# Mixed graph stack over eight dense adjacencies: a fourth column slot for a rows buffer, and the order of refills, fillers and the head

## What was changed

The separate buffer `hm` goes (it now is the first half of `stat`) and the columns get a fourth slot beside the two for turned copies. The refills are queued ahead of the loads of units 4 and 5, and the loads of later strips are put in pairs. Strips are placed anew: one fewer before group 15, the same list for all batches from group 15 on. Stores of turned copies are issued behind both copies; the order behind the MEAN layer is another. In the head, U is loaded with 16 rows to a partition, transposed into full banks and copied by VectorE and ScalarE, two banks each; a first sigmoid runs ahead; the norm of x is moved ahead and cut in two, and the norms behind the K product come directly behind their rows. The semaphore names that go with it are left out.

```diff
-NAT, COL, TURNED = 6, 3, 2
+NAT, COL, TURNED = 6, 4, 2
 HEAD_COL = COL + TURNED
 TILES_AHEAD = NAT // 2
 UNITS, STRIPS = 32, 16
...
 FOLLOW = {
-    MEAN: [("fold", 0, 11), ("rows", 0, 12), ("norm", 0, 12), ("fold", 1, 15), ("strip", 0, 15), ("rows", 1, 15),
-           ("turn", 0, 15), ("product", 2, 15), ("msg", 0, 15), ("logits", 0, 15), ("self", 0, 15), ("norm", 1, 15),
-           ("vector", 0, 15), ("turn", 1, 18), ("msg", 1, 19), ("product", 1, 19), ("self", 1, 19)],
+    MEAN: [("fold", 0, 11), ("rows", 0, 12), ("norm", 0, 12), ("fold", 1, 15), ("product", 2, 15), ("rows", 1, 15),
+           ("strip", 0, 15), ("turn", 0, 15), ("stores", 0, 15), ("product", 1, 15), ("adds", 0, 15), ("msg", 0, 15),
+           ("logits", 0, 15), ("self", 0, 15), ("norm", 1, 15), ("mults", 0, 15), ("turn", 1, 18), ("msg", 1, 19),
+           ("self", 1, 19)],
     CONV0: [("relu", 0, 11), ("msg", 0, 12), ("self", 0, 15), ("relu", 1, 15), ("msg", 1, 17), ("self", 1, 18)],
...
-STRIP_AT = [-8, -1, 8, 15, 21, 25, 28, 32, 36, 39, 43, 46, 50, 54, 57, 61]
-SECOND_STRIP_AT = [-1, 5, 15, 20, 23, 27, 30, 33, 37, 40, 43, 47, 50, 54, 57, 61]
-IN_FOLLOW, SECOND_IN_FOLLOW = 3, 2
-XNORM_AT, SECOND_XNORM_AT = (-13, 28), (2, 28)
+STRIP_AT = [-11, 5, 15, 21, 24, 28, 31, 34, 38, 41, 44, 47, 51, 54, 57, 60]
+SECOND_STRIP_AT = [-1, 5] + STRIP_AT[2:]
+IN_FOLLOW = 2
+XNORM_AT = (1, 28)
 LAST_KPROD_AT = 67
 COEF_AT = 67
...
-    head = [("sums", 0, 0), ("turned", 0, 0), ("sums", 0, 1), ("turned", 0, 1), ("uturn",)]
-    for u in range(UNITS):
-        if u > 1:
-            head += [("sums", 0, u), ("turned", 0, u)]
-        if u > 0:
-            head += [("add", 0, u - 1), ("sim", 0, u - 1), ("mult", 0, u - 1)]
-        if u == 2:
-            head.append(("xnorm", 0, 0))
+    head = [("turned", 0, 0), ("sums", 0, 0), ("uturn",), ("xnorm", 0, 0), ("xscale", 0, 0)]
+    for u in range(1, UNITS):
+        head += [("sums", 0, u), ("turned", 0, u), ("add", 0, u - 1), ("sim", 0, u - 1), ("mult", 0, u - 1)]
+        if u == 8:
+            head.append(("xnorm", 0, 1))
         if u == 9:
-            head += [("weights",), ("xnorm", 0, 1)]
+            head.append(("weights",))
+        if u == 11:
+            head.append(("xscale", 0, 1))
         done = u - 1 - HEAD_LAG
         if done >= 0 and done % 2 == 0:
             head.append(("kprod", 0, done // 2))
     head += [("add", 0, UNITS - 1), ("sim", 0, UNITS - 1), ("mult", 0, UNITS - 1), ("coef", 0)]
     head += [("kprod", 0, i) for i in range(STRIPS) if 2 * i + 1 + HEAD_LAG > UNITS - 1]
-    head += [(name, 0, K_PRODUCT, g) for name in ("fold", "rows", "norm") for g in range(2)]
+    head += [("fold", 0, K_PRODUCT, g) for g in range(2)]
+    head += [(name, 0, K_PRODUCT, g) for g in range(2) for name in ("rows", "norm")]
...
-                if name in ("strip", "logits", "vector", "product"):
+                if name in ("strip", "stores", "logits", "adds", "mults", "product"):
                     if k < batches:
-                        to += {"strip": both("turned", k, follows), "logits": both("sim", k, follows),
-                               "vector": both("add", k, follows) + both("mult", k, follows),
+                        to += {"strip": both("turned", k, follows), "stores": both("store", k, follows),
+                               "logits": both("sim", k, follows),
+                               "adds": both("add", k, follows), "mults": both("mult", k, follows),
                                "product": [("kprod", k, follows - g)]}[name]
...
                     to.append((name, b, p + 1 if name in ("msg", "self") else p, g))
         if k < batches:
             for g in range(2):
-                behind[first + (XNORM_AT if b else SECOND_XNORM_AT)[g]].append(("xnorm", k, g))
+                behind[first + XNORM_AT[g]] += [("xnorm", k, g), ("xscale", k, g)]
             for i, at in enumerate(STRIP_AT if b else SECOND_STRIP_AT):
                 behind[first + at - 1] += both("sums", k, i)
                 if i != follows:
-                    behind[first + at] += both("turned", k, i)
+                    behind[first + at] += both("turned", k, i) + both("store", k, i)
                     behind[first + at + 2] += both("add", k, i) + both("sim", k, i) + both("mult", k, i)
...
     for u in range(UNITS):
         order += [("col", 0, u), ("nat", 0, u)]
-        if u == 1:
+        if u == 0:
             order.append(("x", 0))
         if 4 <= u < 10:
...
             break
-        order += [("x", k), ("col", k, 0), ("nat", k, 0), ("col", k, 1), ("nat", k, 1), ("col", k, 2), ("nat", k, 2),
-                  ("nat", k, 3)]
-        order += fills[:2] + [("nat", k, 4), ("nat", k, 5)] + fills[2:4] + [("col", k, 3), ("col", k, 4)] + fills[4:]
-        order += outs[:1] + [("col", k, 5), ("col", k, 6)] + outs[1:] + [("nat", k, 6), ("nat", k, 7)]
-        for u in range(7, UNITS, 2):
-            order += [(name, k, n) for name, n in (("col", u), ("col", u + 1), ("nat", u + 1), ("nat", u + 2))
-                      if n < UNITS]
+        order += [("x", k)] + [(name, k, u) for u in range(4) for name in ("col", "nat")]
+        order += fills + outs[:1] + [("nat", k, 4), ("nat", k, 5), ("col", k, 4), ("col", k, 5)] + outs[1:]
+        for u in range(6, UNITS, 2):
+            order += [(name, k, n) for name in ("col", "nat") for n in (u, u + 1)]
     return order + [("out", batches - 1, g) for g in range(2)]
 
...
         xb = sb("xb", [P, 3, T, C])
         hk = sb("hk", [P, T, C])
-        hm = sb("hm", [P, T, C])
         stat = sb("stat", [P, 2, T, C])
+
+        hm = stat[:, 0, :, :]
...
 
         def u_bank(j):
-            return (kacc[0], kacc[1], pacc[0], pacc[1])[j]
+
+            return (kacc[0], kacc[1], pacc[0], pacc[1])[j][:, :].bitcast(F16).rearrange("c (t p) -> c t p", p=P)
+
+        def u_from(j):
+            return u_bank(j)
+
+        def u_to(j):
+
+            return uT[:, j // 2, :].rearrange("c (p t) -> c t p", t=T)[:, (j % 2) * H:(j % 2 + 1) * H, :]
 
         def rows_of(k, u):
...
         def _(act):
-            act.dma_start(uraw, U.rearrange("(t p) r -> p t r", p=P)).then_inc(u_loaded, 16)
+            act.dma_start(uraw, U.rearrange("(p t) r -> p t r", t=T)).then_inc(u_loaded, 16)
+
+            act.wait_ge(ident_steps, 2)
+            nc.scalar.activation(wcol[:, :], ident[:, 0:1], ACT.Sigmoid).then_inc(table_loaded, 1)
             for step in steps:
                 name = step[0]
                 if name == "uturn":
-                    for n, j in enumerate((0, 2, 3, 1)):
+                    for n, j in ((1, 1), (3, 3)):
                         act.wait_ge(u_turned, n + 1)
-                        act.wait_ge(uT_low, n + 1)
-                        nc.scalar.activation(uT[C:2 * C, j // 2, (j % 2) * PAIR:(j % 2 + 1) * PAIR],
-                                             u_bank(j)[0:4 * R, :].bitcast(F16), ACT.Copy).then_inc(uT_high, 1)
+                        nc.scalar.activation(u_to(j), u_from(j), ACT.Copy).then_inc(uT_odd, 1)
                 elif name == "weights":
                     act.wait_ge(weights_turned, 1)
...
                     nc.scalar.activation(to, unit_pair(k, u)[:, :], ACT.Copy).then_inc(turned_ready, 1)
-                    if k:
-                        act.wait_ge(turned_ready, n + 1)
-                        act.dma_start(turned[k, u // 2, :, (u % 2) * PAIR:(u % 2 + 1) * PAIR], wt[:, u % TURNED, :])\
-                            .then_inc(wt_stored[u % TURNED], 16)
+                elif name == "store":
+                    _, k, u = step
+                    act.wait_ge(turned_ready, k * UNITS + u + 1)
+                    act.dma_start(turned[k, u // 2, :, (u % 2) * PAIR:(u % 2 + 1) * PAIR], wt[:, u % TURNED, :])\
+                        .then_inc(wt_stored[u % TURNED], 16)
                 elif name == "sim":
                     _, k, u = step
...
+            dve.wait_ge(ident_steps, 2)
+            nc.vector.tensor_copy(identh, ident[:, :]).then_inc(u_split, 1)
             dve.wait_ge(u_loaded, 16)
             for s, kinds in ((0, "hlhl"), (1, "hhll")):
                 for j, kind in enumerate(kinds):
...
             def wide(v):
                 return v.unsqueeze(2).to_broadcast([P, H, C])
 
-            def layernorm(xc, hc):
-                s0, s1, s2, s3, s4 = (small[:, j, :] for j in range(5))
+            def center(xc, hc):
+
+                s0 = small[:, 0, :]
                 then(nc.vector.tensor_reduce(s0, xc, AX.X, ALU.add))
                 then(nc.vector.scalar_tensor_tensor(hc, wide(s0), -1.0 / C, xc, ALU.mult, ALU.add))
                 then(nc.vector.tensor_tensor(tmp[:, :, :], hc, hc, ALU.mult))
                 then(nc.vector.tensor_reduce(s0, tmp[:, :, :], AX.X, ALU.add))
+
+            def scaled(hc):
+
+                s0, s1, s2, s3, s4 = (small[:, j, :] for j in range(5))
                 then(nc.vector.tensor_scalar(s1, s0, 1.0 / C, LN_EPS, ALU.mult, ALU.add))
```

(40 more changed lines are left out.)

## The computation

```python
def reference(x, adj, U, w_scale, Wm0, Ws0, b0, ...):
    h = relu(layernorm(x))
    Ws = 0.5 * (adj + swapaxes(adj, -1, -2));  K = Ws * sigmoid(U @ U.T)   # U: 2048 x 16
    d = rsqrt(maximum(K.sum(-1), 1e-12))
    x = x + w_scale * einsum('bnm,bmc->bnc', K * d[:, :, None] * d[:, None, :], h)
    h = relu(layernorm(x));  A = adj + eye
    x = x + matmul(A, h) / A.sum(2, keepdims=True)
    h = relu(layernorm(x))                                # three graph convolutions
    H = relu(adj @ (h @ Wm0.T) + h @ Ws0.T + b0)
    H = relu(adj @ (H @ Wm1.T) + H @ Ws1.T + b1)
    x = x + adj @ (H @ Wm2.T) + H @ Ws2.T + b2
    h = relu(layernorm(x))
    return x + matmul(adj / clip(adj.sum(2, keepdims=True), 1), h)
```

## Baseline

| what | value |
|---|---|
| time, median of 3 (lowest to highest) | 1979.4 us (1975.59 to 1979.62) |
| the profiled execution: own time, span | 1976.98 us, 1975.2 us |
| TensorE (PE) busy | 1853.6 us, 94% |
| VectorE (DVE), ScalarE (ACT), GpSimd (POOL) busy | 1082.4, 847.6, 464.4 us |
| mean granted clock of TensorE | 0.974 of full speed |
| DMA | 513.81 MB, 260 GB/s over the span |
| chain that ended last | PE 76%, DMA 14%, DVE 5% |

### One profiled run, no edit

How to read it: one execution, slowest core, us unless ns; L and a number is a source line. 1 busy time by engine, 2 the same in 40 slices (tenths; PEclk the granted TensorE clock), 3 DMA queues, 4 the chain that set the end, 5 groups by cost and what they waited for, 6 DMA issues and landing times.

```text
span 1975.2 us, 26943 instructions
## 1 busy us (share of the span) xinstructions
PE 1853.6 (94%) x10024; PEld 761.4 (39%) x10024; DVE 1082.4 (55%) x1981; ACT 847.6 (43%) x1144; POOL 464.4 (24%) x1416
## 2 busy tenths in 40 slices
PE   5869999989999899989999899998999989999898
PEld 3423443334433344333443344433444334443332
DVE  6877546755465554746548365484644845454302
ACT  6853555325543355433554345532455334550000
POOL 3642233112331123211222123321123112330000
PEclk7989999999999899999999899999999999999999
DMA  9973798967889588895889958898688977868000
GB/s 306 314 227 115 248 292 271 403 227 256 279 286 409 182 260 289 305 395 179 270 285 327 369 190 268 269 355 302 218 293 256 373 289 240 276 216 351 1 1 11
DMA packets 387380, 513.81 MB, mean 260 GB/s; under 512 B 49330, under 2 KB 311474, under 8 KB 372914
## 3 DMA queue, kind: packets, MB, share of 16 engines
q1 hardware_dynamic: 352930, 394.50, 62.0%
q10 hardware_dynamic: 34320, 117.59, 14.7%
HBM read 390.40 MB, written 121.63 MB: 259 GB/s over the span
## 4 chain that ended last, share of the span: by engine, by line
PE 76%; DMA 14%; DVE 5%; issue 2%; POOL 1%; ACT 1%; DVEq 0%; POOLq 0%; ACTq 0%
PE pacc L761 47%; DMA col<-in_adj 13%; PE kacc L705 10%; PE unit L679 10%; PE unit L692 3%; PE pacc L738 2%; PE pacc L731 2%; PE pacc L714 1%; PE pacc L722 0%; DVE tmp L532 0%; DVE small L533 0%; PE kacc L714 0%; DMA aT<-in_L_gnn_U 0%; DVE small L530 0%; ACT unit L475 0%
## 5 line engine op out<-in xcount | busy, mean ns | idle before, releaser
L761 PE MATMUL pacc<-aT,stat 128*64 128x512 f32 x4096 | 944.7, 598 | 1.2 <-DVE stat L544 1.2
L761 PEld LDWEIGHTS pacc<-aT,stat 128*64 128x64 f32 x4096 | 275.4, 137 | 517.9 <-issue 517.9
L579 DVE TENSOR_TENSOR nat<-nat,col 128x1024 f32<-128x1024 f32 x224 | 270.1, 1224 | 353.3 <-ACT col L466 352.2
L466 ACT ACTIVATE col<-unit 128x1024 f32<-128x1024 f32 x224 | 229.5, 1025 | 425.8 <-PE unit L679 377.9
L586 DVE SCALAR_TENSOR_TENSOR nat<-nat,unit 128x1024 f32<-128x1024 f32 x228 | 269.4, 1218 | 171.1 <-ACT unit L475 171.0
L475 ACT ACTIVATE unit<-unit 128x1024 f32<-128x1024 f32 x246 | 238.0, 1006 | 257.8 <-PE unit L692 257.8
L679 PE MATMUL unit<-ident,col 128*128 128x128 f32 x1968 | 257.4, 284 | 66.3 <-DMA col<-in_adj 58.2
L402 POOL TENSOR_TENSOR tiny<-kdeg 128x1 f32<-128x1 f32 x128 | 37.6, 293 | 1191.5 <-DVE nat L586 1155.1
L679 PEld LDWEIGHTS unit<-ident,col 128*128 128x128 f32 x1968 | 221.4, 145 | 171.7 <-issue 131.7
L761 PE MATMUL pacc<-aT,hm 128*64 128x512 f32 x1024 | 243.8, 625 | 6.5 <-issue 6.5
L451 ACT ACTIVATE nat<-nat 128x1024 f32<-128x1024 f32 x230 | 240.7, 1054 | 0.3 <-DMA nat<-in_adj 0.3
(11 more groups left out here) (104 smaller groups left out, 1228.2 us busy)
## 6 DMA issues: line engine op xcount, KB each, us to landing
col<-in_adj SPq DMA_DIRECT2D x256, 512.0 KB, 7.6
nat<-in_adj SPq DMA_DIRECT2D x230, 512.0 KB, 5.0
turned_adj<-col ACTq DMA_DIRECT2D x224, 512.0 KB, 7.2
aT<-turned_adj SPq DMA_DIRECT2D x56, 2048.0 KB, 15.7
aT<-in_adj SPq DMA_DIRECT2D x26, 512.0 KB, 7.2
xb<-in_x SPq DMA_DIRECT2D x8, 512.0 KB, 11.2
out<-xb SPq DMA_DIRECT2D x16, 256.0 KB, 9.6
aT<-in_L_gnn_U ACTq DMA_DIRECT2D x1, 128.0 KB, 8.2
```

The source lines that it names most:

```text
L466: nc.scalar.activation(to, unit_pair(k, u)[:, :], ACT.Copy).then_inc(turned_ready, 1)
L579: nc.vector.tensor_tensor(rows, rows, turned_rows, ALU.add).then_inc(sum_ready, 1)
L761: mm = nc.tensor.matmul(pacc[g][e * C:(e + 1) * C, :], rows[:, t, :], tiles_of(aT[:, t, g * PAIR:(g + 1) * PAIR], e), start=(first and t = ...
```

## A guess before measuring

The prediction took TensorE to bound the kernel, busy for 1853.6 of 1975.2 us. Column waits, clock, head and denser strips summed as 1979.4 - 50 - 15 - 5 + 3 = 1912 us, range 1880 to 1955.

## On the chip

Run time went down by 3.6%.

| | before | after |
|---|---|---|
| time, median | 1979.1 us | 1907.66 us (1906.57 to 1909.58, 4 runs) |
| ratio, 95% interval | | 0.9644 (0.9627 to 0.966) |
| span of the profiled execution | 1975.2 us | 1904.8 us |
| TensorE busy | 1853.6 us | 1826.8 us |
| TensorE idle (span less busy) | 121.6 us | 78.0 us |

What follows compares the result with a forecast made beforehand.

Steps and rivals of the forecast that it cites:

- the column wait behind the boundary: Column transposes behind batch boundaries wait for column loads, 58.2 us in 14 waits; 50 us expected to go.
- The clock: Behind six batch boundaries: granted clock 0.83 in 20 us loses 3.4 us each, about 20 us; 15 us counted as gain.
- The fourth slot: At batch boundaries: a fourth column slot lets a column load be issued about two strips ahead; no size of its own.
- The head: Start of the kernel: U's load in long pieces, split copies, early sigmoid and moved norm; 5 us gain counted.
- The denser strips: Thirteen strips in 39 groups instead of twelve, so loads and stores must run some 5% faster; 3 us taken back.
- the strongest way to the other side: Denser strips wait 1 us each, clock drops too: 13 x 7 = 91 us lost, near 2000 us; slower overall: 0.06.

## Review

### Why the prediction was right, and where it was not

**The main cause.** TensorE no longer stops at the batch boundaries, and its clock no longer falls there. Three kinds of entries matter in SyncE's in-order queue there: the column loads (512 KB each, two for each of the 16 strips of the next batch's K product, transposed on TensorE), the rows loads that go with them, and the refills (eight of 2 MB, the next batch's transposed adjacency). Before, TensorE waited 50.9 us for column loads at six boundaries; the second load of strip 2 (the third strip, counted from 0) stood behind four refills and took 26.5 us to land. Now nothing is left of these waits. Read at the first copy of the messages on VectorE in each batch, the kernel after is 19.4 us ahead in batch 1 and 73.8 us ahead in batch 6: about 11 us are won per boundary.

Three parts of the change are needed for it together. With the strips' places moved alone the kernel took 1951.8 us, 26 us less; the column waits went, and a wait of 29.4 us for refills came, because column loads between the refills held up the last four. With all of the change except the new queue order it took 1959.8 us (31.2 us of waits for refills). With all except the fourth column slot it took 1986.6 us, more than the kernel before (54.6 us of waits for refills). With all except the places it took 1973.4 us (52.8 us of waits for columns). Only with all three are the refills issued one behind the other over the last 28 us before the boundary, with no column load between them and no strip that needs a column meanwhile. The rest of the change (the list behind MEAN, the stores behind both copies, the head) stood in the last three of these runs and was never taken away from the kernel after, so that the three parts would be enough without it is not shown.

**What bounds the kernel.** The prediction said: TensorE, and its largest idle place is the column wait behind the boundary, of whose 58.2 us in all it expected 50 us to go. Right: 52.5 us went, 50.9 us of them at the boundaries. Behind the first 160 us the account closes: 50.9 us of column waits and one wait of 4.0 us for VectorE are gone (the latter with the places moved alone as well), the wait for the copy of the messages on VectorE is 12.9 us longer (4.4 to 17.3 us) and that for the norm behind MEAN 6.8 us shorter (8.8 to 2.0 us), which makes 48.8 us less idle time. The last two go with the new list behind MEAN: every kernel with the old list, whatever else was changed in it, has 4.0 to 4.4 us and 8.8 us, and every one with the new list 17.3 us and 2.0 us. The stores behind both copies came and went with that list, so the two are not told apart.

**The clock.** The prediction took the lost full-speed time of one boundary, 3.4 us, for six boundaries, about 20 us, and then counted 15 us because short waits would remain. This term was mis-sized by that discount: behind the first 160 us TensorE's busy time fell by 21.6 us with the same 9432 matmuls. From 880 to 900 us of the kernel before the granted clock was 0.83, a part of the time at 1.2 instead of 2.4 GHz, right behind the 6.0 us wait; in the same place after it is 1.00, and no boundary between full batches has such a stretch. The waits of 1.4 and 0.8 us that remain per batch did not lower the clock. The Trainium skill, "TensorE: Matmul & The Clock Gate", Part 1, says that idling returns the engine to 1.2 GHz and that work has to release it again; the trace agrees, with 0.83 behind the wait and 1.00 without it.

**The fourth slot.** The prediction said that it lets a column load go about two strips ahead. That step was wrong. Alone it brought nothing (1978.7 against 1977.8 us), and in the kernel after with three slots the strips still had no column waits outside the head. What it does is let unit 3's column (the last one in front of the refills) be queued without waiting for the first transposes of the next batch. The prediction saw the refills only as traffic in the way of columns, not as something that could itself come late; this coupling decides the case.

**The head.** The prediction counted 5 us for it. It brought none that can be measured: with the new head alone 1976.6 against 1977.8 us, ratio 1.0002 (0.9986 to 1.0017). U landed in 3.1 instead of 8.2 us, but each of the four copies of its transposes now takes 4.5 to 4.8 us (0.7 to 1.0 us before), so the first sigmoid began at 20.2 us instead of 18.4 us. By the 15th sigmoid the kernel after was 5.6 us ahead (66.0 against 71.6 us), by the next one 1.0 us (73.4 against 74.4 us). No column load was waited for there. TensorE's K product waited for GpSimd, with the next transposes behind it at the lower clock (0.91 from 60 to 80 us), and ScalarE then waited 4.4 us for these:

```profile
67.89 2.75 PE L728 MATMUL kacc<-aT,xs 128*64 128x512 f32 x8 [3.00 <-POOL xs L427]
```

From 80 to 120 us ScalarE was busy for 39.1 of 40 us before and for 38.4 us after: there the head is held by ScalarE and not by its loads. MEAN's first product began at 137.4 us against 141.1 us (with the new head alone at 143.1 us), but a wait of 3.5 us followed for VectorE, which now did the norm of x for the next batch first, and the first rows of MEAN came at 172.2 against 172.1 us.

**The denser strips.** The prediction took back 3 us, and had as the strongest way to the other side 1 us of waiting for each of 13 strips in each of seven batches. Neither happened; not one wait for a column lies between the boundaries in the kernel after, with three slots or four. The 5% by which loads would have to run faster was too low by the prediction's own count, since thirteen strips for twelve is 8%, and it changed nothing.

So the size came out within 5 us (1912 forecast, 1907.7 measured) partly because errors offset each other: the clock gave 6.6 us more than said, the denser strips cost 3 us less and a wait of 4.0 us that was not counted went, while the head gave 5 us less and the list behind MEAN cost 6.1 us.

### What to carry to other kernels

In an in-order queue, an entry that waits for a free buffer delays everything behind it, so a buffer can be worth its whole gain for transfers it never holds: follow what stands behind the entry, not only the load that gets the buffer. Where consumers and bulk refills share a queue, move the consumer's place, the order and the buffer together, and test by taking one away from the full set; here the places alone gave 26 us and the slot alone nothing (the order was not run alone), the whole change 71 us, and the change without the slot was 79 us slower than with it. A wait of some us on TensorE costs more than itself when the clock falls behind it: 21.6 us on top of 48.8 us here.

### What the runs showed of the hardware

With refills queued before it, the issue of a column load (512 KB in pieces of 512 bytes) held SyncE for 12.2 us with the places moved alone and for 19.3 us at the same boundary of the kernel before (20.3 us at the longest), against 0.38 us in the median. An issue is thus not free of time when much is queued before it, and what stands behind it in program order waits as well. In the kernel after this has not gone, only moved: column loads take at most 4.4 us to issue, but the first rows load behind the eight refills held SyncE for 15.1 us, and TensorE waited for nothing that stood behind it.

A copy of 128 x 1024 fp16 values from PSUM took 4.5 to 4.8 us on VectorE and ScalarE alike when neighbouring values were written 32 bytes apart, while 64 x 1024 values written side by side took 0.68 us on VectorE and 1.01 us on ScalarE. Both have 1024 values per partition. The Trainium skill, "SBUF — State Buffer", "Door 1: The DMA port swizzle", says that accesses which go to a new 16-byte line each time pay a penalty; the copies agree with it, by a factor of 4.5 to 7, though other differences (128 partitions for 64) were not taken apart.
